# Opening of a vision-transformer kernel: other order of tokens and statistics, gathers issued without a wait, part of the statistics and three copies on GpSimd

## What was changed

1. GpSimd no longer waits (`pe_a`, 8) for the transposes of size-2 patches before it issues the 32 pixel gathers.
2. All of half 0's tokens are made and measured before anything of half 1 (`ORDER`), and the bias product comes there too. 22 matmuls whose result isn't used (`keep_busy`) follow. In half 1 images 0 and 1 come first; all tokens of half 1 are made before the first step, where three of them stood before.
3. In `heads` the short products of queries and of the third block come before those of the values.
4. Of the first image's 12 stack transfers GpSimd issues three (the last in keys), on a semaphore of its own; SyncE issues nine.
5. The 24 `bn_aggr` for images 2 to 15 leave VectorE; `combined` on GpSimd makes mean (its double, so `rstd` takes a factor of -0.5) and variance of them in six operations over all tiles.
6. In `first_step` VectorE does the nine row maxima with only `rest` between them. The `keep_busy` of 10 before it goes, and the later one is cut from 10 to 4.

```diff
@@ -214,6 +216,7 @@
         out_ok = sem("out_ok")
 
         N_FIRST, N_CONST, N_LATE = 9, 5, 6
+        KEPT_WARM = 22
         S_BANK = [0, 1]
         T_BANK = [2, 3]
         O_BANK = [4, 5]
...
@@ -223,12 +226,17 @@
         ROWS_A, ROWS_B, ROWS_AB, ROWS_C = slice(0, NA), slice(NA, NB), slice(0, NB), slice(NB, NT)
         ADDED = ("dve", "pool", "dve", "pool", "dve", "pool", "dve", "dve")
         PAIRS = B // 2
-        ORDER = ((0, 0), (0, 1), (0, 2), (0, 3), (1, 0), (0, 4), (0, 5), (0, 6), (0, 7)) + tuple((1, q) for q in range(1, PAIRS))
+        ORDER = tuple((t, q) for t in range(TT) for q in range(PAIRS))
         HEADS, SECOND, OTHERS = slice(0, 2 * TT), slice(2 * TT, 4 * TT), slice(4 * TT, NT)
+        ALL_STATS = NT + 4 * TT
 
         def parts(b):
 
             return PART[PARTS * (b.off % 2):PARTS * (b.off % 2 + 1)]
+
+        def stacks(w, n):
+
+            return 16 * (6 * (n // 2 + 1) - (3 if w == 1 and n % 2 == 0 else 0))
 
         def logit_bank(k):
 
...
@@ -302,9 +310,10 @@
                 sp.dma_start(QS[b.off % RING][KQ:KM, :, :], MT[:, :]).then_inc(m_in, 16)
 
             first = Image(0, 0)
-            for part in range(PARTS):
-                for w in range(2):
-                    stack(first, w, part)
+            stack(first, 0, 0)
+            stack(first, 1, 0)
+            stack(first, 0, 1)
+            stack(first, 0, 2)
             for n in range(B):
                 b, f = Image(0, n), Image(0, n + 1)
                 if n + 1 < B:
...
@@ -338,7 +347,6 @@
                 pool.indirect_dma_start(G2[:, F2 * j:F2 * (j + 1), :].rearrange("p f b -> p (f b)"), None, x2, bass.IndirectOffsetOnAxis(ap=I2[:, j:j + 1], axis=0)).then_inc(g2_in, 16)
             for j in range(GP // 2):
                 pool.indirect_dma_start(G1[:, F1 * j:F1 * (j + 1), :].rearrange("p f b -> p (f b)"), None, x1, bass.IndirectOffsetOnAxis(ap=I1[:, j:j + 1], axis=0)).then_inc(g1_in, 16)
-            pool.wait_ge(pe_a, 8)
             for t in range(TT):
                 for g in range(GP):
                     j = t * GP + g
...
@@ -392,6 +400,21 @@
                 rest = ON[:, S // SQ:, :].rearrange("p b (t d) -> p t b d", t=TT)
                 pool.tensor_tensor(rest, OB[:, 2, :, 0:HS].rearrange("p (t b) d -> p t b d", t=TT),
                                    RC[:, 2, :].rearrange("p (t b a) -> p t b a", t=TT, a=1).broadcast_to([P, TT, P // SQ, HS]), ALU.mult).then_inc(on_ok, 1)
+
+            def combined():
+
+
+                pool.wait_ge(stat, ALL_STATS)
+                even, odd = ST[:, OTHERS, 1:3], ST[:, OTHERS, 4:6]
+                pool.tensor_tensor(DF[:, :], ST[:, OTHERS, 1], ST[:, OTHERS, 4], ALU.subtract).then_inc(pair_ok, 1)
+                pool.tensor_tensor(MV[:, OTHERS, :], even, odd, ALU.add).then_inc(pair_ok, 1)
+                pool.wait_ge(pair_ok, 2)
+                pool.tensor_tensor(DF[:, :], DF[:, :], DF[:, :], ALU.mult).then_inc(pair_ok, 1)
+                pool.tensor_scalar(VE[:, OTHERS], MV[:, OTHERS, 1], 1.0 / D, EPS, ALU.mult, ALU.add).then_inc(pair_ok, 1)
+                pool.wait_ge(pair_ok, 4)
+                pool.tensor_scalar(DF[:, :], DF[:, :], 0.25, 0.0, ALU.mult, ALU.add).then_inc(pair_ok, 1)
+                pool.wait_ge(pair_ok, 5)
+                pool.tensor_tensor(VE[:, OTHERS], VE[:, OTHERS], DF[:, :], ALU.add).then_inc(var_ok, 1)
 
             def step(b):
                 f = b + 2
...
@@ -413,8 +436,18 @@
                     low(f, 1)
 
             low(Image(0, 0), 0)
+            first = Image(0, 0)
+            pool.wait_ge(p1_ok, 2)
+            for k in TERMS[1][1]:
+                pool.dma_start(KS[0][HS * k:HS * (k + 1), :, :].rearrange("r h s -> r (h s)"),
+                               parts(first)[1][EMB:2 * EMB, :, :].rearrange("p m s -> p (m s)")).then_inc(pool_in, 16)
+            pool.wait_ge(p2_ok, 2)
+            for k in TERMS[1][2]:
+                pool.dma_start(KS[0][HS * k:HS * (k + 1), :, :].rearrange("r h s -> r (h s)"),
+                               parts(first)[2][EMB:2 * EMB, :, :].rearrange("p m s -> p (m s)")).then_inc(pool_in, 16)
             low(Image(0, 1), 0)
             low(Image(0, 1), 1)
+            combined()
             for n in range(B):
                 step(Image(0, n))
             pool.memset(RE[:, :, 0:1], 1.0).then_inc(tree_init, 1)
...
@@ -554,7 +587,9 @@
                 act.wait_ge((third_ps, q_ps)[w], b.count(1, 1))
                 if b.off >= 2 and w == 0:
                     for i in range(2):
-                        act.wait_ge(stacked[i][b.off % 2], 6 * 16 * (b.off // 2))
+                        act.wait_ge(stacked[i][b.off % 2], stacks(i, b.off - 2))
+                    if b.off == 2:
+                        act.wait_ge(pool_in, 3 * 16)
                 bank, blocks = (BANK[MB], (0, 1)) if w else (BANK[MA], (2,))
                 for n, m in enumerate(blocks):
                     ins = nc.scalar.activation(parts(b)[0][:, m, :], bank[:, n * S:(n + 1) * S], ACT.Identity, bias=BQK[:, m:m + 1])
...
@@ -645,11 +680,8 @@
 
             def first_step():
 
-                tokens(1, 5)
                 front(Image(0, 2))
-                tokens(1, 6)
                 norm(Image(0, 3))
-                tokens(1, 7)
                 values(Image(0, 2))
                 first_part(Image(0, 2), 0)
                 first_part(Image(0, 2), 1)
...
@@ -665,36 +697,35 @@
             tokens(0, 1)
             patches_t(0, 2)
             patches_t(0, 3)
-            tokens(0, 2)
-            tokens(0, 3)
+            for q in range(2, PAIRS):
+                tokens(0, q)
             patches_t(1, 0)
             tokens(1, 0)
-            tokens(0, 4)
             patches_t(1, 1)
-            tokens(0, 5)
             deviations(1, HEADS)
-            tokens(0, 6)
+            tokens(1, 1)
+            patches_t(1, 2)
             front(first)
-            patches_t(1, 2)
+            tokens(1, 2)
+            deviations(2, SECOND)
             act.wait_ge(ld_const, 16 * N_CONST)
             first_part(first, 0)
             first_part(first, 1)
+            values(first)
             middle(first, 0)
+            patches_t(1, 3)
             middle(first, 1)
-            values(first)
-            tokens(0, 7)
-            tokens(1, 1)
-            patches_t(1, 3)
-            tokens(1, 2)
+            tokens(1, 3)
             front(second)
-            deviations(2, SECOND)
-            tokens(1, 3)
             tokens(1, 4)
+            tokens(1, 5)
             first_part(second, 0)
             first_part(second, 1)
             middle(second, 0)
+            tokens(1, 6)
             middle(second, 1)
             values(second)
+            tokens(1, 7)
             first_step()
             for n in range(1, B - 2):
                 step(Image(0, n), n % 2)
...
@@ -823,12 +854,12 @@
                 dve.wait_ge(stat, done[0])
                 variances(tiles)
 
-            def rstd(round_, tiles):
+            def rstd(round_, tiles, share=-1.0):
 
                 dve.wait_ge(sd_ok, round_)
                 nc.vector.reciprocal(RSTD[:, tiles], SD[:, tiles]).then_inc(rstd_ok, 1)
                 dve.wait_ge(rstd_ok, round_)
-                nc.vector.scalar_tensor_tensor(NMR[:, tiles], MV[:, tiles, 0], -1.0, RSTD[:, tiles], ALU.mult, ALU.mult).then_inc(nmr_ok, 1)
+                nc.vector.scalar_tensor_tensor(NMR[:, tiles], MV[:, tiles, 0], share, RSTD[:, tiles], ALU.mult, ALU.mult).then_inc(nmr_ok, 1)
 
             def norm(b):
 
...
@@ -967,23 +998,13 @@
 
             def first_step():
 
-                row_max(first, 0, 0)
-                row_max(first, 0, 1)
-                row_max(first, 0, 2)
-                statistics(1, 4)
-                row_max(first, 0, 3)
-                statistics(1, 5)
-                row_max(first, 0, 4)
-                statistics(1, 6)
-                row_max(first, 0, 5)
-                statistics(1, 7)
-                row_max(first, 0, 6)
+                for u in range(7):
+                    row_max(first, 0, u)
                 rest(Image(0, 2), 0)
+                row_max(first, 0, 7)
                 rest(Image(0, 2), 1)
-                aggregate(OTHERS)
-                row_max(first, 0, 7)
                 row_max(first, 0, 8)
-                rstd(3, OTHERS)
+                rstd(3, OTHERS, -0.5)
 
             def first_low():
 
...
@@ -993,32 +1014,30 @@
 
             for q in range(PAIRS):
                 sums(q)
-            statistics(0, 0)
-            statistics(0, 1)
+            for q in range(PAIRS):
+                statistics(0, q)
+            dve.wait_ge(bpv_ps, 1)
+            nc.vector.tensor_tensor(BPV[:, :], BANK[O_BANK[0]][:, 0:D], BP[:, :], ALU.add).then_inc(bpv_ok, 1)
             statistics(1, 0)
             aggregate(HEADS)
             rstd(1, HEADS)
             norm(first)
-            statistics(0, 2)
-            statistics(0, 3)
+            statistics(1, 1)
+            aggregate(SECOND)
```

(74 more changed lines are left out.)

## The computation

```python
# tokens: patches of size 1, 2 and 4, taken in Hilbert order (idx), 16 patches per token
def _level(x, idx, W, b, p, gp):
    t = x.reshape(Bsz, C, h, p, h, p).transpose(0, 2, 4, 3, 5, 1).reshape(Bsz, h * h, p * p * C)
    t = t[:, idx]
    t = t.reshape(Bsz, h * h // gp, gp * p * p * C)
    return t @ W.T + b
...
outs = [outs[0]] + [_interp_linear(o, n_tokens) for o in outs[1:]]
h = jnp.concatenate(outs, axis=-1) @ Wf.T + bf
h = h + attention(_layernorm(h))      # causal, softmax, 12 heads, with projection
h = h + fast_feedforward(_layernorm(h))  # binary tree of depth 11, 21 nodes, hard decisions
```

## Where the time went without the edit

| | before |
| --- | --- |
| time, median of 3 (lowest to highest) | 334.25 us (333.33 to 336.81) |
| span of the profiled execution | 332.1 us |
| PE, DVE, ACT, POOL busy | 272.1, 224.2, 195.2, 196.6 us |
| bn_stats on the DVE, L812 | 32 of them in the trace's group, 347 ns each |
| PE busy, 52.00 to 63.40 us | 0.00 us, granted clock 0.66 |
| PE busy, 63.40 to 88.00 us | 20.92 us, granted clock 0.88 |
| PE busy, 88.00 to 104.00 us | 14.11 us, granted clock 1.00 |

### One profiled run, no edit

The page is one execution under the profiler, slowest core; times in us unless marked ns, Lnnn a source line. Parts: engine busy times, 40 slices in busy tenths (PEclk is TensorE's granted clock), DMA queues, the critical chain, the costliest instruction groups (busy, mean ns, idle before and its releaser), DMA issues.

```text
span 332.1 us, 8076 instructions
## 1 busy us (share of the span) xinstructions
PE 272.1 (82%) x2638; PEld 206.5 (62%) x2638; DVE 224.2 (68%) x1126; ACT 195.2 (59%) x393; POOL 196.6 (59%) x419
## 2 busy tenths in 40 slices
PE   0569071287998899999999999999999999999873
PEld 0446060276876577677776776776766677876662
DVE  1054010065596879889889889889889897966872
ACT  2551031046346866776866866767767756758770
POOL 3737777300203677677677577577686676565662
PEclk9997858589999999999999999999999999999997
DMA  5613311002551734535524525624325323000028
GB/s 125 210 39 47 76 20 21 12 0 70 111 109 39 106 105 80 108 98 85 113 91 80 120 86 83 124 75 80 116 87 85 110 85 98 3 4 2 1 95 286
DMA packets 26721, 27.28 MB, mean 82 GB/s; under 512 B 6834, under 2 KB 26416, under 8 KB 26680
## 3 DMA queue, kind: packets, MB, share of 16 engines
q1 hardware_dynamic: 23176, 23.69, 30.7%
q0 software_dynamic: 1568, 2.36, 3.3%
q10 hardware_dynamic: 1936, 0.72, 0.8%
HBM read 4.34 MB, written 3.15 MB: 23 GB/s over the span
## 4 chain that ended last, share of the span: by engine, by line
PE 54%; POOL 14%; DVE 13%; issue 8%; DMA 5%; ACT 3%; SPq 3%; POOLq 0%; DVEq 0%; ACTq 0%
POOL G L345 9%; DVE C L856 7%; PE bank L1374 6%; PE bank L1314 5%; PE bank L1318 5%; PE bank L1352 5%; PE bank L1248 4%; PE bank L1267 4%; PE bank L1289 3%; PE bank L1256 3%; POOL PT L372 3%; SPq L296 2%; DMA G<-x,I 2%; PE bank L1377 2%; PE bank L1262 2%
## 5 line engine op out<-in xcount | busy, mean ns | idle before, releaser
L856 DVE CUSTOM_DVE_ANT_0 C<-bank,MASKV 128x256 bf16<-128x256 f32 (+1 forms) x384 | 112.5, 350 | 21.7 <-PE bank L1314 14.8
L572 ACT ACTIVATE PT<-bank 128x512 f32<-128x512 f32 x144 | 82.3, 598 | 39.5 <-PE bank L1352 26.1
L372 POOL TENSOR_SCALAR_AFFINE_SELECT PT<-PT 128x256 f32<-128x256 f32 x144 | 66.3, 473 | 0.1
L368 POOL TENSOR_TENSOR CARRY<-CARRY 1x1 f32<-1x1 f32 x96 | 17.6, 183 | 52.0 <-ACT PT L572 51.6
L350 POOL TENSOR_TENSOR PART<-RES,PART 128x256 bf16<-128x256 f32 (+1 forms) x31 | 28.0, 903 | 25.7 <-ACT PART L566 25.7
L345 POOL DMA_INDIRECT G<-x,I x32 | 30.3, 946 | 14.5 <-issue 9.4
L1374 PE MATMUL bank<-PT,VA 128*32 128x256 f32 x384 | 30.7, 390 | 2.2 <-POOL PT L372 0.8
L856 DVE DVE_READ_ACCUMULATOR2_ANT MX<- 128x1 f32 x384 | 31.8, 83 | 0.1
L812 DVE BATCH_NORM_STATS2 ST<-HT 128x6 f32<-128x192 f32 x32 | 9.5, 347 | 32.8 <-ACT HT L524 32.8
L1318 PE MATMUL bank<-KS,QS 96*128 96x256 bf16 x144 | 27.8, 274 | 1.2 <-DVE MX L856 1.2
L1352 PE MATMUL bank<-QS,KS 98*128 98x256 bf16 x144 | 27.6, 272 | 0.5 <-DMA QS<-MT 0.5
(11 more groups left out here) (167 smaller groups left out, 656.4 us busy)
## 6 DMA issues: line engine op xcount, KB each, us to landing
QS<-PART SPq DMA_DIRECT2D x72, 96.0 KB, 3.6
KS<-PART SPq DMA_DIRECT2D x72, 96.0 KB, 3.4
out<-HT SPq DMA_DIRECT2D x7, 384.0 KB, 3.6
KSL<-PART SPq DMA_DIRECT2D x24, 96.0 KB, 3.2
QSL<-PART SPq DMA_DIRECT2D x24, 96.0 KB, 3.5
G<-x,I POOLq DMA_INDIRECT x42, 2.4
out<-HT SPq DMA_DIRECT2D x2, 192.0 KB, 3.7
WFS<-wft ACTq DMA_DIRECT2D x2, 144.0 KB, 3.2
```

What stands on the lines that cost most here:

```text
L372: pool.affine_select(out=e, in_=e, compare_op=ALU.is_ge, fill=0.0, base=0, pattern=[[0, n], [1, P]], channel_multiplier=-1).then_inc(cut_o ...
L572: nc.scalar.activation(PT[:, v, :], BANK[T_BANK[(SU * par + v) % 2]][:, :], ACT.Exp, scale=SCALE).then_inc(exp_ok, 1)
L856: ins = nc.vector.tensor_tensor_reduce(JUNK[:, n:n + keys], bank[:, j * keys:(j + 1) * keys], MASKV[:, S - keys:S], 1.0, LOWEST, ALU.add, ...
```

## A guess before measuring

The opening was taken as a serial chain through the last of 32 pixel gathers; gains of 4.7, 3.5, 2 and 4 us (14.2) less 2 given back took 334.25 to 322. Predicted 322.5 us, range 319.5 to 327.

## On the chip

The kernel now needs 2.9% less time.

The changed kernel takes 324.56 us (median of four, 324.09 to 325.22) against 334.4 us before (here the median of four as well); the ratio is 0.9705, 95% interval 0.9665 to 0.9746. The profiled execution has a span of 322.4 us against 332.1: 9.7 us less. Some executions fall into a slower state (up to 341.7 us for the kernel before), and all comparisons here are between fast ones, which scatter from 333.2 to 338.7 us over all measurements of the kernel before. Differences between variants are therefore taken from the variants' own medians; the changed kernel, measured again beside the last variants, took 325.04 us, so 0.5 us between two series of executions, each on another chip, is no difference.

The account below looks back on a forecast made before the run.

Parts of the forecast that it names:

- the wait that GpSimd lost: Opening, GpSimd's wait for transposes before the pixel gathers: without it the last gather lands some 4.7 us earlier.
- The way from the last gather to the first parts: From half 1's first transposes to the first parts: 13.2 us, links alone about 9.7 us, so 3.5 us less.
- The stack transfers: Image 0's transfers, from 77.9 to the landing at 89.7: three of twelve 0.6 us issues leave SyncE's queue, 2 us less.
- The first step: From 89.8 to the transposed maxima at 103.29: without 1.61 us of aggregation and 2.5 us of statistics, 4 us less.
- What was to be given back: Second step: image 1's twelve transfers closely follow the first image's and become the limit, costing about 2 us.
- The way to a slower kernel: Opening: slow GpSimd queue, combined statistics delaying first maxima, TensorE at low clock; could end at 337 us; chance of slower 0.02.
- Its third part: Opening, in the way to a slower kernel: TensorE, idle before the last gather, works at the low clock; no separate size.

## Afterwards

### Why the forecast direction and size held, and which terms did not

The kernel was forecast at 322.5 us, and 324.56 was measured: 9.7 us of span won against the 12.2 of the sum (which gives 322.05). The main cause of the gain is the wait that GpSimd lost. With that wait alone removed from the kernel before, it took 329.32 us instead of 334.4; with it alone put back into the changed kernel, 329.19 instead of 324.56. The pixel gathers leave at a fixed pace of 1.25 us, the chain hangs on the last of them, and a start 4.7 us earlier (17.60 instead of 22.31 us) moves everything behind it. This step of the forecast held within 0.1 us in the trace.

**The way from the last gather to the first parts** (the first bf16 parts of image 0's queries and keys) was forecast 3.5 us shorter and became 3.36 shorter (13.25 to 9.89 us). Taking tokens and statistics of other images out of the first image's way came to what adding up the links said, but no run took that reordering alone. The order of the short products, queries' before values', is part of it: with the old order alone the kernel took 326.25 us beside 325.04. So are the 22 unused matmuls in TensorE's idle time before the last gather, to which the forecast gave no term: without them 325.82 us, with the first transposes at 1.05 us for four instead of 0.64.

**The stack transfers**, twelve copies of 96 KB that put the first image's parts where the scores read them, were forecast 2 us shorter, because three of twelve issues of 0.6 us leave SyncE's queue. They became 0.3 us shorter. This step failed: it took the issuing queue for the limit. Issuing did become 3 us shorter, from 8.11 us between the first and the last issue to 5.15, but the twelve landed hardly sooner: 8.74 us between the first and the last landing became 8.40, about 0.8 us for each transfer either way. The last one took 3.66 us from issue to landing before and takes 6.2 now. So the pace of the landings was about as slow as that of the issues already, and it doesn't follow them. What sets the pace of the landings was not tried. With SyncE issuing all twelve again, first parts to first scores took 12.90 us against 12.81, so the three issues on GpSimd bought nothing in this stage. The DMA engines' share over the stage was 0.75 against 0.47 before, and GpSimd's three transfers took 5.1 us to land at the median. The Trainium skill (DMA: Bandwidth & Descriptors, section "Issuing engines are not separate DMA queues") says that DMAs of all issuers run on the same engines and that a second issuer saves issue time only; the trace agrees, with those 0.09 us. The transfers of the second image, issued from 77.1 us, share the engines too, but holding them back brought the scores only 0.2 us forward.

**The first step** was forecast 4 us shorter, because four pairs of statistics (2.5 us) and 24 aggregations (1.61 us) leave VectorE. VectorE's busy time in it did fall, from 12.28 to 8.51 us, and the step shortened by 0.8 us only. This step failed on its assumption that VectorE would remain the limit. It now waits for TensorE, 2.26 and 1.27 us, while that works through the queries and values of the third image between two scores. With the aggregations put back on VectorE just ahead of those waits, the kernel took 325.07 us, nothing that can be told from 324.56 or 325.04: there they are hidden. Of the 3.2 us that are missing, about half is TensorE's clock, for which the forecast had no term. In the kernel before, the clock was 1.00 all through this step, which had ten unused matmuls in front. In the changed kernel these are gone (the change itself removes them), TensorE is idle for 2.0 us before the first scores, and from 84 to 88 us the granted clock is 0.57: four query matmuls take 1.91 us and not 1.03. With the clock at 1.00 throughout, the same step takes 11.1 us against 12.7 in three traces of variants, so 1.6 us are the clock's in this execution. In a second trace of the same kernel the clock was low for longer and the step took 13.91 us, 2.8 us more than at full clock; six traces of variants in which it fell have 12.6 to 13.8 us, and a seventh, with the aggregations back at their old place, 15.55. The rest, 1.6 us, is there at full clock too, where VectorE still waits 0.69 and 1.27 us for TensorE between scores; that TensorE's order of work sets it is read from these rows, and no run changed that order.

**What was to be given back**, 2 us in the second step because the second image's transfers would be late, was not. SyncE had issued them all by 86.7 us, the last landed at 90.1, and the scores that need them start at 94.3. The second step's maxima are as far ahead of the old ones (9.2 us) as the first step's. That this term was wrong the other way covered 2 of the 5 us by which the others fell short, and that is luck. The last 0.5 us came later: from the ninth image's maxima on, two steps took 13.01 us instead of 12.63 in the trace before and none of these in the trace after. What makes a step longer there was not looked into.

**The way to a slower kernel** that was named, a slow queue on GpSimd and combined statistics that delay the maxima, did not come about: GpSimd issued its three transfers in 0.55 us each, and its six operations were done at about 83 us, long before the maxima at 93.5. Its third part was TensorE at the low clock behind the last gather. There the granted clock was 0.83 over the 9.9 us to the first parts, against 0.78 over that stretch before, so it cost nothing more than it had. The low clock that did cost came later, in the first step, which neither the forecast nor this way to a slower kernel had.

### What to carry to other kernels

When work is taken off an engine that bounds a stage, work out the same stage for the next engine before booking the gain: here 3.8 us less on VectorE gave 0.8 us, and 2.3 with the clock at 1.00. Before a second queue is given DMAs to issue, compare the spacing of the landings with that of the issues: here it was 0.79 and 0.74 us before, and closer issues left it at 0.76. And when unused matmuls are trimmed, give them the length of the idle time: ten took 3.4 us in a gap of 2.0 and gave back most of what they won, four together with the second image's transfers held back brought the kernel from 325.04 to 323.18 us.

### What the runs showed of the hardware

The cost of a low clock can exceed that of the delay ahead of it. With the 24 aggregations (1.68 us) back at their old place on VectorE the kernel took 4.5 us more at the median and 3.9 in the traces: 1.6 in the first step, and 2.3 in the second, which TensorE entered after 2.81 us of idle time at a granted clock of 0.50, that is 1.2 GHz of 2.4.

Whether the clock falls isn't settled by the length of one idle stretch. After 2.0 us before the first scores it fell (both traces of the changed kernel), after 1.8 us in one variant it did not. With four unused matmuls there and 0.62 us of idle time it did, at 84 us again, behind waits for row maxima of 0.3 us each; with 0.36 us and the same waits it did not. In two traces of the same changed kernel the second group of transposes after the gather took 1.06 us in one and 0.60 us in the other, at 0.72 and 1.00 granted from 58 to 64 us. The Trainium skill (TensorE: Matmul & The Clock Gate, "Part 1: The HAM clock gate") has the clock in two states and the moment of a change depend on a phase that isn't tied to the kernel, so that it differs from run to run; these rows agree.

The profile's share of the DMA engines came to more than all of them when transfers were issued closely, where the kernel before reached at most 0.86 (stretches of 2 us, the changed kernel and then the one before):

```profile
74.00:76.00 2.00, 2.00 (x12) 1.34 (x10) 1.29 (x5) 0.47 (x2) 0.34 (x1) 1.00 1.12 129
```

```profile
82.00:84.00 2.00, 2.00 (x12) 1.87 (x11) 1.93 (x9) 1.26 (x4) 0.00 (x0) 1.00 0.86 157
```

The packets' times add up to more, and no more bytes move: 129 GB/s against 157. The twelve transfers of 96 KB landed 0.76 us apart on average in the changed kernel, 0.78 with SyncE issuing all, and 0.79 in the kernel before, whatever the spacing of their issues (0.47, 0.64 and 0.74 us).
